# Two grouped convolutions with residuals: x and the result moved in twelve one-channel parts per unit instead of six two-channel parts

## The diff under test

Each part of x and of the result is one channel instead of two. The positions in SyncE's order that are counted in parts are scaled with it. A store of part p waits for the add of the pair of channels that holds it. All transfers of x have half the bytes per partition, 1792 instead of 3584, and there are twice as many.

```diff
-PARTS = 6
+PARTS = 12
 CP = CG // PARTS
 
 LAG = 30
-GAIN_PART = 2
-RELOAD_LAG = 2
+GAIN_PART = 4
+RELOAD_LAG = 4
...
             def store(u, p):
-                sp.wait_ge(x2_done, PAIRS * u + (p + 1) * CP // 2)
+                sp.wait_ge(x2_done, PAIRS * u + p // 2 + 1)
                 here = slice(p * CP, (p + 1) * CP)
                 sp.dma_start(out_h[u, :, p * CP * N:(p + 1) * CP * N],
                              X[u % NX][:, here].rearrange("p c b v -> p (c b v)")).then_inc(x_stored[u % NX][p], 16)
...
                         move_gain(u + 2)
                     store(u, p)
                     reload(PARTS * u + p - RELOAD_LAG)
-                    if u % 2 == 1 and p == 3 and (u + 5) // 2 < NGROUP:
+                    if u % 2 == 1 and p == 6 and (u + 5) // 2 < NGROUP:
                         reload_w0((u + 5) // 2)
-                    if u % 2 == 0 and p == 1 and u // 2 + 2 < NGROUP:
+                    if u % 2 == 0 and p == 2 and u // 2 + 2 < NGROUP:
                         place_rows(u // 2 + 2)
```

## The computation

```python
def _gn(v, G=32, eps=1e-5):
    B_, C_, H_, W_ = v.shape
    g = v.reshape(B_, G, C_ // G, H_, W_)
    m = jnp.mean(g, axis=(2, 3, 4), keepdims=True)
    s = jnp.var(g, axis=(2, 3, 4), keepdims=True)
    return ((g - m) / jnp.sqrt(s + eps)).reshape(v.shape)

def _L0_conv_ref(x, pe, weight, bias):      # circular, 56 taps along H
    xp = x + pe
    x_cat = jnp.concatenate([xp, xp[:, :, :H - 1, :]], axis=2)
    out = lax.conv_general_dilated(x_cat, weight, window_strides=(1, 1), padding='VALID', dimension_numbers=('NCHW', 'OIHW', 'NCHW'), feature_group_count=C)
    return out + bias[None, :, None, None]

def _L1_conv_ref(x, k):                     # 3 x 3, zero padding
    return lax.conv_general_dilated(x, k, window_strides=(1, 1), padding=((1, 1), (1, 1)), rhs_dilation=(1, 1), dimension_numbers=('NCHW', 'OIHW', 'NCHW'), feature_group_count=C)

x = x + _L0_conv_ref(_gn(x), L0_conv_pe, L0_conv_weight, L0_conv_bias)
x = x + _L1_conv_ref(_gn(x), L1_conv_k)
```

## Baseline

| | before |
|---|---|
| median of 3 launches | 1370.98 us (1370.50 to 1371.47) |
| the profiled execution: its time / its span | 1369.57 us / 1367.5 us |
| TensorE matmul busy | 1283.9 us (94%) |
| ScalarE busy | 1175.9 us (86%) |
| VectorE busy | 1131.1 us (83%) |
| GpSimd busy | 1103.6 us (81%) |
| granted clock of TensorE | 0.998 of full speed |
| main DMA queue | 124464 packets, 399.79 MB, 83.5% of the 16 engines' span |
| loads of x / stores of the result | 384 of 448.0 KB each / 384 of 448.0 KB each, median 6.0 us / 4.6 us to landing |
| chain of waits that ended last | TensorE 64%, SyncE's queue 8%, VectorE 7%, DMA 7%, issue 6%, ScalarE 4%, GpSimd 3% |

### Profiler output for the unedited kernel

The page is one execution under the profiler, slowest core; times in us unless marked ns, Lnnn a source line. Parts: engine busy times, 40 slices in busy tenths (PEclk is TensorE's granted clock), DMA queues, the critical chain, the costliest instruction groups (busy, mean ns, idle before and its releaser), DMA issues.

```text
span 1367.5 us, 41984 instructions
## 1 busy us (share of the span) xinstructions
PE 1283.9 (94%) x14848; PEld 719.1 (53%) x14848; DVE 1131.1 (83%) x1892; ACT 1175.9 (86%) x4770; POOL 1103.6 (81%) x1929
## 2 busy tenths in 40 slices
PE   0789999999999999999999999999999999999998
PEld 0245555555555555555554555555555555555555
DVE  3678988888988888898888898888889888888853
ACT  5699998999999989899898999999989989999750
POOL 2489888888988888888888898888888888889842
PEclk9999999999999999999999999999999999999999
DMA  9439988998998888898898899899889889988543
GB/s 379 190 98 313 328 313 309 313 313 296 332 307 316 313 311 299 311 334 303 310 315 308 292 329 324 302 314 316 306 303 337 302 307 312 316 305 305 194 152 149
DMA packets 124769, 402.48 MB, mean 294 GB/s; under 512 B 16528, under 2 KB 18064, under 8 KB 124560
## 3 DMA queue, kind: packets, MB, share of 16 engines
q1 hardware_dynamic: 124464, 399.79, 83.5%
q10 hardware_dynamic: 96, 0.01, 0.0%
HBM read 220.65 MB, written 176.16 MB: 290 GB/s over the span
## 4 chain that ended last, share of the span: by engine, by line
PE 64%; SPq 8%; DVE 7%; DMA 7%; issue 6%; ACT 4%; POOL 3%; ACTq 1%; DVEq 0%; POOLq 0%
PE conv L350 18%; PE conv L342 16%; PE conv L358 15%; PE conv L371 14%; DMA GAIN<-X 6%; SPq L186 6%; POOL XN L595 3%; DVE X L296 3%; DVE X L287 2%; SPq L195 2%; ACT XN L521 2%; DVE GAINS L254 1%; ACT ROWS L531 1%; DVE SCALE L279 1%; POOL SHIFT L592 1%
## 5 line engine op out<-in xcount | busy, mean ns | idle before, releaser
L595 POOL TENSOR_SCALAR XN<-X,NEG,SCALE 128x336 f32<-128x336 f32 x1792 | 1080.6, 621 | 0.2 <-issue 0.2
L342 PE MATMUL conv<-XN,W 64*56 64x448 f32 x3072 | 720.6, 540 | 35.8 <-DVE X L296 33.9
L350 PE MATMUL conv<-XN,W 64*56 64x448 f32 x3072 | 746.5, 541 | 0.1
L371 PE MATMUL conv<-XN,W 64*57 64x448 f32 x3072 | 724.7, 544 | 21.5 <-POOL XN L595 18.7
L358 PE MATMUL conv<-XN,W 64*56 64x432 f32 x3072 | 718.5, 528 | 0.0
L296 DVE TENSOR_TENSOR X<-conv,X 128x896 f32<-128x896 f32 x384 | 417.3, 1087 | 94.2 <-PE conv L358 93.6
L488 ACT ACTIVATE SKIP<-X 128x336 bf16<-128x336 f32 x1024 | 477.8, 469 | 3.0 <-issue 3.0
L287 DVE TENSOR_TENSOR X<-conv,X 128x896 f32<-128x896 f32 (+1 forms) x512 | 427.5, 835 | 17.8 <-PE conv L371 17.6
L358 PEld LDWEIGHTS conv<-XN,W 64*56 64x56 f32 x3072 | 237.5, 126 | 101.7 <-issue 54.7
L371 PEld LDWEIGHTS conv<-XN,W 64*57 64x57 f32 x3072 | 200.9, 128 | 165.2 <-issue 104.5
L350 PEld LDWEIGHTS conv<-XN,W 64*56 64x56 f32 x3072 | 220.4, 126 | 97.5 <-PE conv L342 27.5
(11 more groups left out here) (40 smaller groups left out, 552.9 us busy)
## 6 DMA issues: line engine op xcount, KB each, us to landing
X<-x SPq DMA_DIRECT2D x384, 448.0 KB, 6.0
out<-X SPq DMA_DIRECT2D x384, 448.0 KB, 4.6
W<-w SPq DMA_DIRECT2D x32, 1008.0 KB, 8.8
W<-w SPq DMA_DIRECT2D x32, 348.0 KB, 6.4
GAIN<-X SPq DMA_DIRECT2D x128, 21.0 KB
W<-ROWS SPq DMA_DIRECT2D x120, 1.3 KB
W<-ROWS ACTq DMA_DIRECT2D x8, 1.3 KB
MARKS<-marks SPq DMA_DIRECT2D x1, 57.5 KB, 6.5
```

The costliest lines, as they stand in the source:

```text
L342: nc.tensor.matmul(conv1[q // 2 % 2][LIVE[s], q % 2, 0:N], W1[u // 2 % 2][PART[s], c, 1, :], normalised(1, u)[PART[s], c].rearrange("p b v ...
L350: nc.tensor.matmul(conv1[q // 2 % 2][LIVE[s], q % 2, 0:N], W1[u // 2 % 2][PART[1 - s], c, 2 - 2 * s, :], normalised(1, u)[PART[1 - s], c]. ...
L371: nc.tensor.matmul(conv0[WIDE[s], n % 3, 0:N], W0[u // 2 % 2][PART[s], c, 0:OUT], normalised(0, u)[PART[s], c].rearrange("p b v -> p (b v) ...
L595: last = nc.gpsimd.tensor_scalar(normalised(l, u)[:, :, b, :], X[u % NX][:, :, b, :], NEG[l][u % 2][:, b:b + 1], SCALE[l][u % 2][:, b:b + ...
```

## Measured

Run time went up by 3.3%.

The changed kernel takes 1415.53 us (1413.32 to 1420.85, 4 launches) against 1370.90 us (4 launches): a ratio of 1.0331, with a 95% interval of 1.0308 to 1.0353. It is slower by 44.6 us. The profiled execution has a span of 1413.0 us, 45.5 us more than before.

What follows compares the result with a forecast made beforehand. TensorE, busy 38.95 of 40 us, was taken to bound the kernel. About 0.9 us of issue and 0.5 us of bytes per pair of units, over some 30 pairs, gave 42 us: 1371 + 42 = 1413 us, range 1382 to 1480.

Steps and rivals of the forecast that it cites:

- the place of one store and one load in SyncE's order: In SyncE's queue between the rows and GAIN: the pair's other store and reload add about 0.9 us per pair of units.
- the delay passes through to the end: At TensorE's wait for VectorE's adds: already waiting there, it passes on about 1.4 us per pair, 42 us over some 30.
- The term for GAIN waiting behind the bytes ahead of it: At GAIN's transfers: 459 KB directly ahead drain in 1.5 us, a third counted, 0.5 us per pair of units.
- the way to over 1450 us: At the DMA engines, share 0.89: if twice the packets of half the size cost a tenth more, they become a bound.
- The other issues of the twelve parts: Elsewhere in SyncE's order: twelve more issue pairs per two units, 0.9 us each, still fit into its idle time.
- The way to a faster kernel: At GAIN's landing: smaller transfers shorten its 2.3 us wait by more than 0.9 us, ending near 1365 us; chance faster 0.05.

## Review

### Why the prediction was right, and which of its terms was not

The prediction was that the kernel gets slower by 42 us, to 1413 us, because SyncE now issues a store and a load between the constant rows and GAIN in every second unit. The kernel took 1415.53 us, 44.6 us more.

**The main cause: the place of one store and one load in SyncE's order.** This was the mechanism forecast, and it holds. Placing the rows after both channels of the pair, with the twelve parts kept, brought the kernel to 1375.57 us, 0.44% (0.25% to 0.63%) above the kernel before; placing them one part earlier with the old six parts made that kernel slower by 5.8%. SyncE's queue shows the term: GAIN's transfers began 0.11 us after the rows before (median), and 1.06 us after the change. The prediction put 0.9 us on it per pair of units; it was 0.95 us in the median and 1.00 us in the mean over the 30 pairs. VectorE's wait for GAIN grew from 78.5 to 112.0 us.

**That the delay passes through to the end.** The prediction argued that TensorE is busy for 38.95 of 40 us and already waits at this place, so that nothing absorbs a later GAIN. TensorE's wait for these adds grew from 33.9 to 66.0 us, 32.1 us over 30 waits, close to the 33.5 us by which VectorE's wait grew. This step held.

**The term for GAIN waiting behind the bytes ahead of it was wrong.** The prediction counted 0.5 us per pair of units, a third of the time in which the 459 KB drain. From the start of GAIN's issue to its reduction it took 3.43 us before and 3.46 us after (medians): next to nothing. An effect shows at twice the bytes: with six parts and 917 KB in two transfers directly ahead it took 4.13 us. The third of the drain time had no row behind it. The Trainium skill, page DMA: Bandwidth & Descriptors, section Anatomy of one DMA, states a fixed cost of about 2 us for a transfer however small, for transfers issued by GpSimd. GAIN's are issued by SyncE, and from the start of the second one's issue to the reduction it took 2.64 us in the median, before and after; as all of them have 21 KB, no run here shows how much of that is fixed.

**The clock filled the gap, and was not forecast.** The 15 us of that wrong term (30 times 0.5 us) were made up by something that the prediction left out. TensorE's stall before these adds went from a median of 0.97 to 1.92 us, with single stalls up to 3.56 us. After seven of the 30, of 2.17 to 3.56 us, the granted clock was at 0.50 for about 3 us: seven of 29 stretches of 40 us had a mean of 0.96, and none before the change. TensorE's busy time for the same instructions grew by 11.1 us. With the stall shortened by useless matrix multiplications, at nearly the same wait for GAIN (108.4 and 110.0 us), the kernel took 1402.57 us where the changed kernel beside it took 1413.13 us: 10.6 us, in the main for the clock. So the mechanism was forecast, but that the sum came out within 3 us was luck: one term too many and one too few were of like size. Of the 45.5 us by which the span grew, 32 us are longer stalls and 11 us lowered clock, where the sum had 27 us of issue and 15 us of bytes.

**The packets were no bound.** That the DMA engines, at a share of 0.89, would be overrun by twice the packets was kept as the way to over 1450 us. The main queue's packets went from 124464 to 235056, and its share from 83.5% to 83.3% of a span 3.3% longer. The other issues of the twelve parts were to fit into SyncE's idle time. They nearly did: its queue held issues for 1000 us instead of 595 us, and what the twelve parts cost by themselves is the 0.44% of the kernel with the old place, about 6 us. Of these, 1.7 us are longer stalls of TensorE, 0.7 us its busy time, and the rest isn't settled.

**The way to a faster kernel did not open.** The prediction named one, that smaller transfers in flight would let GAIN land sooner. From its issue to its reduction GAIN took 3.46 us, against 3.43 us before.

### What to carry to other kernels

When the parts of a transfer are made smaller, the positions of other work in the same issuing order, counted in parts, have to be held against what they stand before and after, and not only scaled: here "after part 1 of 6" became "after part 2 of 12" (counted from 0), half a pair of channels earlier, and one store and one load slipped between two steps that an engine waits for. Where a late small transfer stalls TensorE, price the stall at least at its length, and look at the granted clock behind every stall for the rest: here it fell after one of 2.17 us and not after one of 2.94 us. And add up the issues of the critical chain before the bytes (here 2.85 us for the rows, 1.55 us for GAIN, and now 0.95 us between them): the bytes were the smaller matter.

### What the runs showed of the hardware that was not expected

- Issuing a store or load of 224 KB occupied SyncE's queue no shorter than one of 448 KB: 0.45 us for either (medians over the run), against 0.34 us for a store and 0.43 us for a load before. So with twice the parts the queue's time for them doubled, while the DMA engines' total time grew by only about 3%.
- A small transfer came no later behind 459 KB issued just ahead of it (3.46 us against 3.43 us, from issue to reduction), but 0.7 us later behind 917 KB in two transfers (4.13 us), and 0.2 us later behind 917 KB in four (3.67 us).
- Adding work to TensorE made the changed kernel faster by 0.75% (1413.13 to 1402.57 us), as its clock stayed up: 0.995 instead of 0.988 on average.
